# Graph layers over one adjacency matrix: row sums and own features stacked on 128 partitions for one product, in narrow passes

## The chip, the cores and the metric

The kernel runs on one core of one Trainium2 chip. The metric is the device time of a run in microseconds, the median of several runs. TensorE multiplies, VectorE (DVE) and ScalarE (ACT) work element by element, SyncE (SP) issues the large loads, GpSimd (POOL) a few small ones. All data are float32.

## The reference

`x` is 8192 x 64, `adj` 8192 x 8192. Four layers are added to `x`, each on `h = relu(layernorm(x))`; the first multiplies by `adj` twice, so `adj` is gone through five times (five sweeps).

```python
x = x + L0(h)   # twice: h = tanh(concat([adj @ h, h]) @ W[k])       sweeps 1, 2
x = x + L1(h)   # adj @ (h @ weight) + bias                          sweep 3
x = x + L2(h)   # adj @ (h * keep / 0.9),  keep = u >= 0.1           sweep 4
x = x + L3(h)   # deg = adj.sum(1); concat([h, adj @ h / (deg + 1)]) @ W.T   sweep 5
```

## The kernel before, in words

The nodes are cut into 16 blocks of 512, `adj` into 16 x 16 blocks of 1 MB. SP loads blocks into a ring of eight (some are kept or held longer). A *row* is one block of nodes in one sweep: `row.r` counts them from 0 to 79, `row.i` is the block of nodes. Sweeps 1 and 3 go through the rows downwards in the matrix, 2, 4 and 5 upwards. `make_plan` writes the order of the work out by hand; every engine goes through that one list and takes its part:

- A *block* is a product of one block of `adj` with the features of 128 nodes at a time. A `single` or `late` block serves one sweep (`one_product`, 64 output columns: two products of 256 nodes, one to each half of the array's columns). A `double` or `early` block serves two sweeps at once (`two_products`, 128 columns by 512 nodes), so one load is used twice.
- *first* (`take_first`, DVE) moves what `single` blocks and earlier sweeps (`partial`) gathered for the row into `sums`; *doubles* (`take_doubles`) adds what the row's double blocks gave for this sweep, and ACT saves the other half into `partial`. *added* (`take_added`) and *added_both* (`take_both`) add late and early blocks, which use two `spare` banks, into `partial`.
- *turn* (sweeps 1, 2 and 5): ACT puts the row's own features into `own_by_pair`, TensorE transposes them (L656) into a spare bank, ACT copies them to `own_t`.
- *post*: TensorE multiplies `sums` with the sweep's weights (L681) and `own_t` with the own weights (L685); in sweep 4 it only transposes (L679). The weights stand twice in a block-diagonal 128 x 128 matrix, so one product serves two groups of 128 nodes. Then `finish` (DVE) adds to `x` and normalizes for the next sweep; ACT takes the tanh.
- *degree*: `add_degrees` (DVE) sums `adj` blocks as they pass (L844 to L848) and folds a row (L852 to L857). `degrees` (L697) adds the parts up with TensorE; `take_degrees` forms `deg_plus` = degree + 1 and its reciprocal `rdeg`, which sweep 5 uses.

At the end of a sweep the next one can't begin with its own blocks, since its operands come out of the last posts; the plan fills in late blocks there. In sweep 4 blocks of sweep 5 are taken ahead.

Of the kernel before, what the change touches and what calls it, by code (L numbers as in the profile page):

```python
# [61 lines left out]
DEGREES_LATER = (0,)  # L62
# [8 lines left out]
OWN_WEIGHTS = {1: 0, 5: 1, 2: 2}  # L71
CONSTS = 8
# [31 lines left out]
def make_plan():  # L104
# [23 lines left out]
    def row_of(row, post_at, hoisted=False):  # L128
# [13 lines left out]
        if row.sweep == 3 and row.i >= 2 or row.r and ROWS[row.r - 1].sweep == 4 and ROWS[row.r - 1].i in DEGREES_LATER:  # L142
            at[min(2, total)].append(("degree", ROWS[row.r - 1]))
# [10 lines left out]
    def upwards(sweep, beyond):  # L154
# [18 lines left out]
        plan.append(("degree", before))  # L173
# [27 lines left out]
    for row in ROWS[:NB]:  # L201
# [19 lines left out]
        for n, j in enumerate(row.single):  # L221
            plan.append(("block", Block(count[0], row, j, "single", n == 0, n == len(row.single) - 1)))
            count[0] += 1
            if n == (at_first if row.r else NB // 2):
                plan.append(("turn", row))
                if row.r:
                    plan.append(("post", ROWS[row.r - 1]))
            for start, clump in zip(starts, clumps):
                if start == n:
                    for k, js in clump:  # L230
                        early(k, js)
            if row.r and n == min(3, len(row.single) - 1):
                plan.append(("degree", ROWS[row.r - 1]))
# [75 lines left out]
    or b.row.sweep == 4 and b.kind == "double" and b.row.i in DEGREES_LATER  # L309
    or b.row.sweep == 3 and b.kind == "double"]  # L310
DEGREE_ROWS = [row for what, row in PLAN if what == "degree"]


def degree_half(row):

    return 0 if row.sweep == 1 else 1
# [57 lines left out]

def rows_with_own(r):

    return sum(row.own for row in ROWS[: r + 1])
# [7 lines left out]
def kinds_with_banks():  # L385

    found, counts = [], {}
    for what, of in PLAN:
        kind = "added" if what == "added_both" else what
        if kind in ("added", "turn") or what == "degree" and of is DEGREE_ROWS[-1]:  # L390
# [31 lines left out]
def gnn_kernel(nc, adj, x, w_both, w_own, bias, u, identity, ones, out):  # L422
# [5 lines left out]
    with ctx:  # L428
# [14 lines left out]
        partial = sb("partial", [P, NB, 2, HALF])  # L443
        resid = sb("resid", [P, NT, F])
        w_both_sb = sb("w_both_sb", [P, SWEEPS, 2 * F])
        w_own_sb = sb("w_own_sb", [P, 3, 2 * F])
# [4 lines left out]
        sums = sb("sums", [P, 2, HALF])  # L451
        own_t = sb("own_t", [P, 2, HALF])
        own_by_pair = sb("own_by_pair", [P, 2, 2, 2 * F])
        deg_part = sb("deg_part", [P, 2 * BLOCK])
        deg_quarter = sb("deg_quarter", [P, 2, NB, SQUARES])
# [36 lines left out]
        deg_squared = sem("deg_squared")  # L492

# [88 lines left out]
        def _(pool):  # L582
            pool.memset(w_both_sb[:, :, :], 0.0).then_inc(weights_cleared, 1)
            pool.memset(w_own_sb[:, :, :], 0.0).then_inc(weights_cleared, 1)
# [6 lines left out]
        def _(pe):  # L591
# [21 lines left out]
            def single(b):  # L613
                if b.first and b.row.r >= 2:
                    wait_new(first_taken, b.row.r - 1)
# [43 lines left out]
            def post(row):  # L659
# [3 lines left out]
                else:  # L663
                    wait_new(first_taken, row.r + 1)
# [9 lines left out]
                mixed = row.own and row.sweep != SWEEPS  # L674
                to = acc[:, :].rearrange("p (w h k f) -> p w k h f", w=2, h=2, k=2)
                for k in range(2):
                    cut = slice(k * P, (k + 1) * P)
                    if row.sweep == 4:
                        last = nc.tensor.transpose(to[:, 0, k], sums[:, row.r % 2, cut], ident[:, :].rearrange("p (h f) -> p h f", h=2))  # L679
                        continue  # L680
                    last = nc.tensor.matmul(  # L681
                        to[:, 0, k], sums[:, row.r % 2, cut],
                        w_both_sb[:, row.sweep - 1, :].rearrange("p (h f) -> p h f", h=2), start=True, stop=not mixed)
                    if row.own:
                        last = nc.tensor.matmul(  # L685
                            to[:, 0 if mixed else 1, k], own_t[:, row.r % 2, cut],
                            w_own_sb[:, OWN_WEIGHTS[row.sweep], :].rearrange("p (h f) -> p h f", h=2),
                            start=not mixed, stop=True)
                last.then_inc(posted, 1)

            def degrees():

                wait_new(fold_made, 1)
                wait_new(deg_squared, len(DEGREE_ROWS))
                acc = next_spare()
                for part in range(2):
                    last = nc.tensor.matmul(acc[:, 0:NB * SQUARES], fold_sb[:, :],  # L697
                                            deg_quarter[:, part].rearrange("p i b -> p (i b)"), start=part == 0, stop=part == 1)
                last.then_inc(deg_summed, 1)

            for what, of in PLAN:
# [9 lines left out]
                elif what == "degree" and of is DEGREE_ROWS[-1]:  # L711
                    degrees()

        @block.scalar
        def _(act):
# [8 lines left out]
            def pair_own(row):  # L724

                wait_operand(act.wait_ge, row.sweep, row.i)
                own = operand[:, tiles(row.i), half_of(row.half)].rearrange("p (h k) f -> p k h f", k=2)
                nc.scalar.copy(own_by_pair[:, row.r % 2].rearrange("p k (h f) -> p k h f", h=2), own).then_inc(own_paired, 1)
# [4 lines left out]
            act.wait_ge(weights_cleared, 2)  # L733
            for h in range(2):
                part = half_of(h)
                act.dma_start(w_both_sb[part, :, half_of(h)], w_both[part]).then_inc(consts_loaded, 16)
                act.dma_start(w_own_sb[part, 0:2, half_of(h)], w_own[0:F]).then_inc(consts_loaded, 16)
                act.dma_start(w_own_sb[part, 2, half_of(h)], w_own[F:P, 0]).then_inc(consts_loaded, 16)
# [6 lines left out]
            for what, row in PLAN:  # L745
# [3 lines left out]
                if what == "doubles" and row.sweep > 1:  # L749

                    act.wait_ge(blocks_used, used(row, "double"))
                    act.wait_ge(first_taken, row.r + 1)
                    other = half_of(1 - row.half)
                    for h in range(2):
                        last = nc.scalar.copy(partial[half_of(h), row.i, 1 - row.half, :], double_acc[slot][other, nodes_of(h)])  # L755
                    last.then_inc(partial_saved, 1)
                elif what == "turn":
# [5 lines left out]
                    nc.scalar.copy(own_t[:, slot, :], spare[use % 2][:, 0:HALF]).then_inc(own_ready, 1)  # L763
# [21 lines left out]
        def _(dve):  # L785
# [50 lines left out]
            def add_degrees(n, b):  # L836
# [13 lines left out]
                if n + 1 == len(DEGREE_BLOCKS) or DEGREE_BLOCKS[n + 1].row is not b.row:  # L850
# [6 lines left out]
                    nc.vector.reduce_sum(deg_quarter[:, degree_half(b.row), b.row.i, :],  # L857
# [9 lines left out]
            def take_first(row):  # L867

                if row.r >= 2:
                    dve.wait_ge(posted, row.r - 1)  # L870
                to, before = sums[:, row.r % 2, :], partial[:, row.i, row.half, :]
                if row.single:
                    dve.wait_ge(blocks_used, used(row, "single"))
                    got = single_acc[row.r % 2][:, 0:HALF]
# [3 lines left out]
                if not row.single:  # L878
                    nc.vector.tensor_copy(to, before).then_inc(first_taken, 1)
                elif HELD_OVER[row.r]:  # L880
                    nc.vector.tensor_tensor(to, got, before, ALU.add).then_inc(first_taken, 1)  # L881
                else:
                    nc.vector.tensor_copy(to, got).then_inc(first_taken, 1)

            def take_doubles(row):
                dve.wait_ge(blocks_used, used(row, "double"))
                dve.wait_ge(first_taken, row.r + 1)
                own, other = half_of(row.half), half_of(1 - row.half)
                got = double_acc[row.r % 2]
                for h in range(2):  # L890
                    to = sums[half_of(h), row.r % 2, :]
# [149 lines left out]
```

## Time and profile before

| | us |
|---|---|
| median of 3 runs (2344.63 to 2344.77) | 2344.7 |
| the profiled execution | 2345.1 |
| span of its profile | 2343.2 |
| TensorE busy, products | 2303.6 |
| DVE busy | 1073.8 |
| ACT busy | 138.9 |

A profile gives, for each engine, when it worked and what ended its idle time. PE stands for TensorE's products, PEld for its weight loads. A product of float32 stands in it as two passes, each with a weight load. The *chain* is followed back from the last instruction to what released it, and so on; work beside the chain costs nothing. The granted clock of TensorE was 1.00 of its full speed in every stage.

### The profile page before, as it was taken

What the parts mean: (1) busy time and instruction counts of PE and PEld (TensorE: products, weight loads), DVE (VectorE), ACT (ScalarE), POOL (GpSimd) and SP (SyncE); (2) the same over time, 40 slices, a digit from 0 to 9 for tenths busy, and PEclk for the clock granted to TensorE, in tenths of its full rate; (3) what the DMA queues carried; (4) which work ended last, traced back from release to release, by engine and by line L of the source; (5) the groups of instructions that cost most, each with busy time, mean ns of one, the idle gap of its engine ahead of it and who ended that gap; (6) DMA issues with size and microseconds to landing.
All of it is one profiled execution on the core that took longest, in us unless ns stands there. A gap on an engine that the chain in (4) does not pass through costs nothing.

```text
span 2343.2 us, 23661 instructions
## 1 busy us (share of the span) xinstructions
PE 2303.6 (98%) x9540; PEld 1146.1 (49%) x9540; DVE 1073.8 (46%) x2164; ACT 138.9 (6%) x315; POOL 9.9 (0%) x22
## 2 busy tenths in 40 slices
PE   5999999999999999999999999999999999999999
PEld 3454545554555444444444444444445455454466
DVE  7886555655654211100089887887412111000723
ACT  1000000000002221100010000000000000000001
POOL 0000000000000000000000000000000000000000
PEclk9999999999999999999999999999999999999999
DMA  9999999999997788888969888887899999999998
GB/s 384 421 420 420 365 387 375 387 348 388 381 376 295 281 293 296 291 303 301 347 251 355 310 310 309 315 325 261 311 384 387 388 374 389 381 379 375 396 403 351
DMA packets 118492, 820.86 MB, mean 350 GB/s; under 512 B 14448, under 2 KB 18672, under 8 KB 19184
## 3 DMA queue, kind: packets, MB, share of 16 engines
q1 hardware_dynamic: 113904, 814.79, 89.9%
q10 hardware_dynamic: 3712, 2.46, 0.3%
q0 software_dynamic: 768, 2.10, 0.3%
q8 instruction: 76, 1.25, 0.2%
q14 instruction: 32, 0.26, 0.0%
HBM read 817.20 MB, written 2.10 MB: 350 GB/s over the span
## 4 chain that ended last, share of the span: by engine, by line
PE 93%; DMA 4%; DVE 2%; SPq 0%; issue 0%; ACT 0%; DVEq 0%
PE double_acc L632 58%; PE spare L632 12%; PE single_acc L608 11%; PE spare L608 10%; DMA ring<-in_adj 3%; PE natural L681 1%; DMA resid<-in_x 1%; PE natural L685 1%; PE spare L656 1%; DVE centred L811 0%; DVE stats L799 0%; SPq L571 0%; DVE deg_part L848 0%; DVE deg_part L847 0%; DVE moments L802 0%
## 5 line engine op out<-in xcount | busy, mean ns | idle before, releaser
L632 PE MATMUL double_acc<-ring,operand 128*128 128x512 f32 x3136 | 1364.7, 593 | 2.5 <-DVE operand L960 1.6
L632 PEld LDWEIGHTS double_acc<-ring,operand 128*128 128x128 f32 x3136 | 589.0, 190 | 725.2 <-issue 716.9
L892 DVE TENSOR_TENSOR sums<-double_acc,sums 64x256 f32<-64x256 f32 x120 | 50.6, 421 | 706.5 <-PE double_acc L632 705.6
L608 PE MATMUL single_acc<-ring,operand 128*64 128x256 f32 x2624 | 299.6, 383 | 25.6 <-DVE operand L825 23.9
L632 PE MATMUL spare<-ring,operand 128*128 128x512 f32 x680 | 298.9, 595 | 2.2 <-DMA ring<-in_adj 2.2
L848 DVE TENSOR_TENSOR deg_part<-deg_part,ring 128x1024 f32<-128x1024 f32 x214 | 262.2, 1225 | 7.4
L847 DVE TENSOR_TENSOR deg_part<-deg_part,ring 128x1024 f32<-128x1024 f32 x214 | 262.1, 1225 | 7.2
L608 PEld LDWEIGHTS single_acc<-ring,operand 128*64 128x64 f32 x2624 | 183.8, 137 | 144.8 <-DVE operand L825 29.5
L865 DVE TENSOR_TENSOR partial<-spare,partial 64x256 f32<-64x256 f32 (+1 forms) x239 | 101.1, 423 | 311.0 <-PE spare L608 154.1
L608 PE MATMUL spare<-ring,operand 128*64 128x256 f32 x1840 | 204.8, 380 | 0.9 <-DVE partial L865 0.9
L632 PEld LDWEIGHTS spare<-ring,operand 128*128 128x128 f32 x680 | 126.7, 190 | 157.6 <-issue 154.6
L608 PEld LDWEIGHTS spare<-ring,operand 128*64 128x64 f32 x1840 | 130.4, 137 | 79.0 <-issue 16.3
L755 ACT COPY partial<-double_acc 64x256 f32<-64x256 f32 x90 | 32.9, 365 | 1052.6 <-PE double_acc L632 1052.1
L811 DVE TENSOR_SCALAR centred<-resid,moments,rsd 128x64 f32<-128x64 f32 x256 | 62.9, 310 | 2.3
L763 ACT COPY own_t<-spare 128x256 f32<-128x256 f32 x48 | 17.9, 372 | 749.8 <-PE spare L656 687.0
L681 PE MATMUL natural<-w_both_sb,sums 128*128 128x128 f32 x256 | 49.3, 284 | 1.9 <-DVE sums L892 1.9
L681 PEld LDWEIGHTS natural<-w_both_sb,sums 128*128 128x128 f32 x256 | 38.7, 191 | 20.1 <-issue 16.2
L799 DVE BATCH_NORM_STATS2 stats<-resid 128x6 f32<-128x64 f32 x256 | 38.7, 214 | 13.5 <-DMA resid<-in_x 11.9
L722 ACT ACTIVATE sd<-moments,eps 128x4 f32<-128x4 f32 x64 | 18.9, 297 | 345.7 <-DVE moments L802 345.7
L881 DVE TENSOR_TENSOR sums<-single_acc,partial 128x256 f32<-128x256 f32 x40 | 17.0, 424 | 45.7 <-PE single_acc L608 32.2
L685 PE MATMUL natural<-w_own_sb,own_t 128*128 128x128 f32 x192 | 37.1, 275 | 0.0
L844 DVE TENSOR_TENSOR deg_part<-ring 128x1024 f32<-128x1024 f32 x29 | 35.4, 1219 | 0.2
(59 smaller groups left out, 548.6 us busy)
## 6 DMA issues: line engine op xcount, KB each, us to landing
ring<-in_adj SPq DMA_DIRECT2D x756, 1024.0 KB, 7.0
held<-in_adj SPq DMA_DIRECT2D x17, 1024.0 KB, 9.6
resid<-in_x SPq DMA_DIRECT2D x16, 128.0 KB, 16.7
kept<-in_adj SPq DMA_DIRECT2D x2, 1024.0 KB, 11.7
for_layer<-in_u POOLq DMA_DIRECT2D x16, 128.0 KB, 2.4
out_rows<-for_layer ACTq DMA_DIRECT2D x16, 128.0 KB, 7.2
w_both_sb<-in_w_both ACTq DMA_DIRECT2D x2, 80.0 KB, 10.9
w_own_sb<-in_w_own ACTq DMA_DIRECT2D x2, 32.0 KB, 12.5
```

The source lines that it names most:

```text
L608: last = nc.tensor.matmul(acc[half_of(h), 0:HALF], operand[:, b.j * TPB + t, half_of(b.row.half)], stream[:, t, nodes_of(h)], start=b.firs ...
L632: last = nc.tensor.matmul(acc[:, :], operand[:, b.j * TPB + t, :], stream[:, t, :], start=b.first and t == 0, stop=b.last and t == TPB - 1)
L681: last = nc.tensor.matmul(to[:, 0, k], sums[:, row.r % 2, cut], w_both_sb[:, row.sweep - 1, :].rearrange("p (h f) -> p h f", h=2), start=T ...
L685: last = nc.tensor.matmul(to[:, 0 if mixed else 1, k], own_t[:, row.r % 2, cut], w_own_sb[:, OWN_WEIGHTS[row.sweep], :].rearrange("p (h f) ...
L755: last = nc.scalar.copy(partial[half_of(h), row.i, 1 - row.half, :], double_acc[slot][other, nodes_of(h)])
L799: last = nc.vector.bn_stats(stats[:, slot, t, :], values[:, t, :])
L811: last = nc.vector.tensor_scalar(centred[:, t, :], values[:, t, :], moments[:, slot, t, 0:1], rsd[:, t:t + 1], ALU.subtract, ALU.mult)
L844: nc.vector.tensor_tensor(acc, data[:, 0:2 * BLOCK], data[:, 2 * BLOCK:], ALU.add)\
L847: link(nc.vector.tensor_tensor(acc, acc, data[:, 0:2 * BLOCK], ALU.add))
L848: nc.vector.tensor_tensor(acc, acc, data[:, 2 * BLOCK:], ALU.add).then_inc(deg_added, 1)
L865: return nc.vector.tensor_tensor(to, got, to, ALU.add)
L892: last = nc.vector.tensor_tensor(to, got[own, nodes_of(h)], to, ALU.add)
```

## The change

`sums` and `own_t` become one buffer `stack` with 128 partitions: the row's sums on the 64 partitions of its half, its own features on the other 64, for all 512 nodes. The weights stand above each other in `w_stack` (128 x 64). A post is then one product per 64 nodes: eight products of 64 nodes x 64 weight columns, two to each group of 128 nodes, one in each half of the array's columns. Sweep 3 has no own features: its half of the weights is zero. `partial` is laid out in the same way. VectorE's and ScalarE's moves follow the layout: what was 128 x 256 in one operation is 2 of 64 x 256 (`take_first`, `take_added`, the copy of own features), what was 2 of 64 x 256 is one of 64 x 512 (`take_doubles`, the saving of the other half), `take_both` is one of 128 x 512. A row with only double blocks has no `first` any more.

In sweep 5 the own features must not be divided by the degree, so ACT multiplies them by degree + 1 ahead of the product, in four operations, and VectorE's separate addition goes. For that the degrees must be known earlier: rows 0 to 8 sum them in sweep 2, the rest as before, and the product over three parts stands in sweep 4, row 10. In sweep 1 post and turn change places, in sweep 5 all posts that wait stand ahead of the turns.

```diff
-DEGREES_LATER = (0,)
+DEGREES_LATER = (0, 1, 2, 3, 4, 5, 6, 7, 8)
+DEGREES_AT = 10
...
+        if row.sweep == 4 and row.i == DEGREES_AT:
+            at[min(2, total)].append(("degree", row))
...
             if n == (at_first if row.r else NB // 2):
-                plan.append(("turn", row))
                 if row.r:
                     plan.append(("post", ROWS[row.r - 1]))
+                plan.append(("turn", row))
...
-        if row.i in (NB - 1, NB - 2):
+        if row.i == NB - 1:
             steps = [("turn", row), ("post", ROWS[row.r - 1])]
             unposted = []
-        elif row.i % 2:
-            steps = [("post", unposted[0]), ("turn", row), *[("post", of) for of in unposted[1:]], ("turn", ROWS[row.r + 1])]
+        elif row.i == NB - 2 or row.i % 2:
+            steps = [*[("post", of) for of in unposted], ("turn", row)]
             unposted = []
-        if row.i == NB - 1:
-            steps.append(("degree", ROWS[row.r - 1]))
+            if row.i != NB - 2:
+                steps.append(("turn", ROWS[row.r + 1]))
...
     if b.row.sweep == 1 and b.kind == "single" and (b.row.i not in DEGREES_LATER or b.j == b.row.i)
-    or b.row.sweep == 4 and b.kind == "double" and b.row.i in DEGREES_LATER
+    or b.row.sweep == 2 and b.kind == "double" and b.row.i in DEGREES_LATER
     or b.row.sweep == 3 and b.kind == "double"]
...
                 if row.sweep == 4:
+                    to = acc[:, 0:TPB * F].rearrange("p (h k f) -> p k h f", h=2, k=2)
+                    for k in range(2):
+                        last = nc.tensor.transpose(to[:, k], stack[:, row.r % 2, k * P:(k + 1) * P],
+                                                   ident[:, :].rearrange("p (h f) -> p h f", h=2))
+                else:
+                    for t in range(TPB):
+                        for c in range(2):
+                            nodes = slice(t * P + c * F, t * P + (c + 1) * F)
+                            last = nc.tensor.matmul(acc[half_of(c), t * F:(t + 1) * F], stack[:, row.r % 2, nodes],
+                                                    w_stack[:, row.sweep - 1, :], start=True, stop=True)
...
+                if row.sweep == SWEEPS:
+                    act.wait_ge(deg_taken, 1)
+                    for t in range(TPB):
+                        at = (t % 2) * 2 * F + (t // 2) * F
+                        last = nc.scalar.activation(
+                            own_by_pair[:, slot].rearrange("p k f -> p (k f)")[:, at:at + F],
+                            operand[:, row.i * TPB + t, half_of(row.half)], ACT.Copy, scale=deg_plus[:, row.i, t:t + 1])
...
-                    for h in range(2):
-                        last = nc.scalar.copy(partial[half_of(h), row.i, 1 - row.half, :], double_acc[slot][other, nodes_of(h)])
-                    last.then_inc(partial_saved, 1)
+                    nc.scalar.copy(partial[other, row.i, :], double_acc[slot][other, :]).then_inc(partial_saved, 1)
...
-                    nc.scalar.copy(own_t[:, slot, :], spare[use % 2][:, 0:HALF]).then_inc(own_ready, 1)
+                    for h in range(2):
+                        last = nc.scalar.copy(stack[half_of(1 - row.half), slot, nodes_of(h)], spare[use % 2][half_of(h), 0:HALF])
+                    last.then_inc(own_ready, 1)
...
             def take_first(row):
+                if row.double and not row.single:
+                    return
...
+                    for h in range(2):
+                        to = stack[part, row.r % 2, nodes_of(h)]
+                        if HELD_OVER[row.r]:
+                            last = nc.vector.tensor_tensor(to, got[half_of(h), 0:HALF], partial[part, row.i, nodes_of(h)], ALU.add)
...
             def take_doubles(row):
...
+                if row.sweep == 4:
+                    for h in range(2):
+                        last = nc.vector.tensor_tensor(stack[half_of(h), row.r % 2, 0:HALF], got[part, nodes_of(h)],
+                                                       before[:, nodes_of(h)], ALU.add)
+                else:
+                    last = nc.vector.tensor_tensor(stack[part, row.r % 2, :], got[part, :], before, ALU.add)
...
             def take_added(row, number, count):
-                add_to(partial[:, row.i, row.half, :], got, ("added", count, row.sweep) in FRESH).then_inc(added_taken, 1)
+                for h in range(2):
+                    last = add_to(partial[half_of(row.half), row.i, nodes_of(h)], got[half_of(h), 0:HALF],
+                                  ("added", count, row.sweep) in FRESH)
+                last.then_inc(added_taken, 1)
...
             def take_both(row, number, count):
-                for sweep in (1, 2):
-                    for h in range(2):
-                        last = add_to(partial[half_of(h), row.i, sweep - 1, :], got[half_of(sweep - 1), nodes_of(h)],
-                                      ("added", count, sweep) in FRESH)
-                last.then_inc(added_taken, 1)
+                add_to(partial[:, row.i, :], got[:, :], ("added", count, 1) in FRESH).then_inc(added_taken, 1)
...
                 if row.sweep == SWEEPS:
                     dve.wait_ge(posted, row.r + 1)
-                    own = natural[slot][:, TPB * F:2 * TPB * F].rearrange("p (t f) -> p t f", t=TPB)
-                    link(nc.vector.tensor_tensor(value, own, value, ALU.add))
```

## Rows read from the trace of the kernel before

**Rows 1.** The page, part 1: busy us of each engine

```profile
PE 2303.6 (98%) x9540; PEld 1146.1 (49%) x9540; DVE 1073.8 (46%) x2164; ACT 138.9 (6%) x315; POOL 9.9 (0%) x22
```

**Rows 2.** Chain of the whole run: start us, us, what

```profile
147.19 11.51 DMA ring<-in_adj
```

**Rows 3.** Busy us by stage: length, then PE, PEld, DVE, ACT, POOL, clock, DMA, GB/s

```profile
100.00:200.00 100.00, 98.14 (x530) 51.37 (x528) 79.27 (x102) 2.12 (x6) 0.00 (x0) 1.00 1.01 421
...
725.00:1180.00 455.00, 452.89 (x1311) 212.84 (x1311) 67.55 (x297) 72.89 (x126) 1.21 (x2) 1.00 0.83 301
1180.00:1650.00 470.00, 467.51 (x1416) 214.77 (x1414) 385.16 (x601) 15.79 (x46) 7.51 (x14) 1.00 0.83 305
...
2250.00:2300.00 50.00, 50.00 (x442) 34.81 (x440) 17.98 (x70) 6.96 (x21) 0.00 (x0) 1.00 1.01 421
```

**Rows 4.** Chain of 2245 to 2343 us, sweep 5

```profile
2251.98 0.87 PE spare L697 x4
...
2313.03 16.22 DMA ring<-in_adj
...
2338.39 0.44 DVE resid L965
```

**Rows 5.** Chain of 876 to 913 us, sweep 2

```profile
879.61 0.22 PE natural L681 x2
...
880.27 0.22 PE natural L685 x2
880.50 27.47 PE double_acc L632 x64
```

**Rows 6.** Timeline of 16.395 to 16.41 us, sweep 1

```profile
16.40 0.14 PEld L608 LDWEIGHTS single_acc<-ring,operand 128*64 128x64 f32 x2 [1.86 <-DVE operand L825]
16.40 0.44 PE L608 MATMUL single_acc<-ring,operand 128*64 128x256 f32 x2 [1.40 <-DVE operand L825]
```

**Rows 7.** Chain of 110 to 135 us, sweep 1

```profile
118.07 3.45 PE single_acc L608 x32
...
129.65 3.60 PE single_acc L608 x32
```

**Rows 8.** Chain of 1636 to 1690 us, start of sweep 4

```profile
1657.87 3.63 PE double_acc L632 x8
...
1663.75 3.44 PE double_acc L632 x8
```

**Rows 9.** Instructions by line and form: xcount, busy us, mean ns, idle before

```profile
L847 DVE TENSOR_TENSOR deg_part<-deg_part,ring 128x1024 f32<-128x1024 f32 x214 | 262.1, 1225 | 7.2
...
L865 DVE TENSOR_TENSOR partial<-spare,partial 64x256 f32<-64x256 f32 x144 | 60.8, 422 | 155.3 <-PE spare L632 153.5
...
L865 DVE TENSOR_TENSOR partial<-spare,partial 128x256 f32<-128x256 f32 x95 | 40.3, 424 | 155.7 <-PE spare L608 154.1
...
L852 DVE TENSOR_TENSOR deg_part<-deg_part 128x512 f32<-128x512 f32 x32 | 22.1, 692 | 1.1
```

**Rows 10.** Timeline of 721.5 to 742 us, sweep 1 to 2

```profile
724.29 0.49 PE L681 MATMUL natural<-w_both_sb,sums 128*128 128x128 f32 x2 [0.94 <-DVE sums L892]
...
731.40 1.95 PE L608 MATMUL spare<-ring,operand 128*64 128x256 f32 x16 [0.25 <-DVE partial L865]
...
738.74 1.95 PE L608 MATMUL spare<-ring,operand 128*64 128x256 f32 x16 [0.70 <-DVE partial L865]
```

**Rows 11.** Timeline of 1171.5 to 1200 us, sweep 2 to 3

```profile
1192.88 0.42 DVE L864 COPY partial<-spare 128x256 f32<-128x256 f32 x1 [0.94 <-PE spare L608]
...
1193.34 0.42 DVE L881 TENSOR_TENSOR sums<-single_acc,partial 128x256 f32<-128x256 f32 x1
...
1197.89 2.41 PE L632 MATMUL double_acc<-ring,operand 128*128 128x512 f32 x5 [0.98 <-DVE operand L960]
```

**Rows 12.** Timeline of 1649.9 to 1654 us, sweep 3 to 4

```profile
1650.94 1.95 PE L608 MATMUL spare<-kept,operand 128*64 128x256 f32 x16 [0.48 <-DVE partial L865]
...
1653.83 0.44 PE L679 MATMUL natural<-ident,sums 128*128 128x128 f32 x2 [0.94 <-DVE sums L879]
```

More of the change, by code:

```diff
@@ L172, in upwards @@
         plan.append(("first", bottom))
-        plan.append(("degree", before))
         fill_with(fills[1])
@@ L372, in rows_with_doubles, with rows_with_first @@
     return sum(bool(row.double) for row in ROWS[: r + 1])
+def rows_with_first(r):
+    return sum(bool(row.single or not row.double) for row in ROWS[: r + 1])
 def rows_with_own(r):
@@ L389, in kinds_with_banks @@
         kind = "added" if what == "added_both" else what
-        if kind in ("added", "turn") or what == "degree" and of is DEGREE_ROWS[-1]:
+        if kind in ("added", "turn") or what == "degree":
             found.append((kind, counts.get(kind, 0)))
@@ L710, in _ @@
                     {"turn": turn, "post": post}[what](of)
-                elif what == "degree" and of is DEGREE_ROWS[-1]:
+                elif what == "degree":
                     degrees()
@@ L885, in take_doubles @@
+                last.then_inc(first_taken, 1)
             def take_doubles(row):
-                dve.wait_ge(blocks_used, used(row, "double"))
-                dve.wait_ge(first_taken, row.r + 1)
-                own, other = half_of(row.half), half_of(1 - row.half)
+                part, other = half_of(row.half), half_of(1 - row.half)
                 got = double_acc[row.r % 2]
-                for h in range(2):
-                    to = sums[half_of(h), row.r % 2, :]
-                    last = nc.vector.tensor_tensor(to, got[own, nodes_of(h)], to, ALU.add)
+                if row.single:
+                    dve.wait_ge(blocks_used, used(row, "double"))
+                    dve.wait_ge(first_taken, rows_with_first(row.r))
+                    before = stack[part, row.r % 2, :]
+                else:
+                    dve.wait_ge(posted, row.r - 1)
+                    wait_partial(dve.wait_ge, row)
+                    if added_to(row):
+                        dve.wait_ge(added_taken, added_to(row))
+                    dve.wait_ge(blocks_used, used(row, "double"))
+                    before = partial[part, row.i, :]
@@ L893, in take_doubles @@
+                if row.sweep == 4:
+                    for h in range(2):
+                        last = nc.vector.tensor_tensor(stack[half_of(h), row.r % 2, 0:HALF], got[part, nodes_of(h)],
+                                                       before[:, nodes_of(h)], ALU.add)
+                else:
+                    last = nc.vector.tensor_tensor(stack[part, row.r % 2, :], got[part, :], before, ALU.add)
                 last.then_inc(sums_ready, 1)
                 if row.sweep == 1:
-                    for h in range(2):
-                        saved = partial[half_of(h), row.i, 1 - row.half, :]
-                        last = add_to(saved, got[other, nodes_of(h)], ("doubles", row.r, row.sweep + 1) in FRESH)
@@ L898, in take_doubles @@
-                    last.then_inc(partial_added, 1)
+                    add_to(partial[other, row.i, :], got[other, :], ("doubles", row.r, row.sweep + 1) in FRESH)\
+                        .then_inc(partial_added, 1)
             def take_added(row, number, count):
@@ L999, in _ @@
                     finish(of)
-                elif what == "degree" and of is DEGREE_ROWS[-1]:
+                elif what == "degree":
                     take_degrees()
```

97 lines of the change are left out of this document (43 added, 54 removed).

## The prediction

> **What bounds the kernel now.** I read the page's busy times first, then the chain that ended last over the whole run, then the busy times by stage, and last TensorE's order of work around single posts. TensorE is busy for 2303.6 of 2343.2 us [rows 1], and the chain is almost all TensorE blocks, so what TensorE saves is saved, except where a transfer sets the pace. There are two such places. At the start the chain goes through a ring load that lands after 11.5 us and releases TensorE at 158.7 us [rows 2]; the stage 100 to 200 us moves 421 GB/s with its DMA engines full [rows 3]. At the end a ring load of 16.2 us stands in the chain at 2313.0 us [rows 4], and the stage before it runs at 421 GB/s again [rows 3]. A block is 1 MB, so at 421 GB/s it takes 2.49 us, and the single blocks there need only 1.73 us of TensorE (half of what two are shown to take below). Time saved on TensorE before 158.7 us or in sweep 5 is therefore handed back as a longer wait for the next load. Between them (rows 3 of sweep 1 to the end of sweep 4) TensorE sets the pace. Inside that stretch the hand-overs from sweep to sweep are a chain through VectorE, with TensorE waiting (the part on VectorE below).
>
> **A post now.** In sweep 2 a post is eight passes of 128 columns (fp32 runs each product as two passes): from 879.61 to 880.50 us, 0.89 us, 0.11 us a pass [rows 5]. Sweep 1 and 5 posts are the same, sweep 3's are four passes (0.44 us), sweep 4's two transposes (0.22 us, unchanged by the diff).
>
> **A post after.** Sixteen passes of 64 nodes by 64 weight columns, alternating between the two halves of the array's columns. The trace has no such pass. That two halves work side by side is seen: two weight loads and two products of 64 columns start together at 16.40 us [rows 6], and 32 passes of 256 columns take 3.45 us [rows 7], 216 ns for each pair. 512 columns take 3.44/8 = 429 ns [rows 8], 256 take 216, 128 take 110: proportional to columns, with no visible constant. So 64 columns come to 55 ns, in each half eight passes one behind the other: 0.44, say 0.45 us. The bounds are 0.43 us (216/4 a pass) and, if a pass can't go below the shortest in the trace, 8 x 110 = 0.88 us. I take the lower end, since three lengths lie on one line. An own post then saves 0.435 us, a sweep 3 post nothing.
>
> The Trainium skill warns against exactly this cut: "TensorEngine Tiling (Array Packing)", Performance Considerations, says that each matmul has some 60 cycles of overhead and that a tiling factor should not be taken from a dimension that is already small. The passes of this trace show no such constant down to 128 columns; no run here shows 64 yet. By that rule the post would stay near 0.88 us and the change would be slower, which is the first rival below.
>
> **Switching the width.** TensorE pays for going from 128-wide work to 64-wide work and back: 32 passes behind a 128-wide stretch take 3.60 instead of 3.45 us [rows 7], a double block behind 64-wide work 3.63 instead of 3.44 us [rows 8]. That is 0.15 and 0.19 us, 0.35 us for both. Whether the narrow post adds a pair depends on its neighbours in the order:
> - Sweep 1: single, turn, post, early blocks becomes single, post, turn, early. The post joins the 64-wide side, so no pair is added. Thirteen posts lie behind 158.7 us: 13 x 0.435 = -5.7 us.
> - Sweep 2, rows 12 to 1: the post stands between double blocks, and a pair is added: 0.45 + 0.35 = 0.80 against 0.89. Twelve posts: -1.0 us.
> - Sweep 3: most posts follow a single block and precede doubles, so the switch is there anyway. Rows 6, 5 and 4 have no single block; the posts before them gain a pair: 3 x 0.35 = +1.05 us.
> - Sweep 5: posts first, then turns, the same count of switches.
>
> **VectorE.** An addition costs 0.42 us on 64 x 256 as on 128 x 256, and 0.69 us on 128 x 512 [rows 9], so splitting an operation over two halves adds 0.42 us and joining two halves into 64 x 512 (not in the trace; between 0.42 and 0.69, taken at 0.69) saves 0.15. Split are the sums of a row (first) and the late groups (added); joined are the doubles and, with four into one, the early groups. ScalarE's copies are split or joined alike; it is nearly idle. All this lies under TensorE's blocks except at the hand-overs:
> - Sweep 1 to 2: the last post starts 0.15 earlier (TensorE waits 0.94 us for the sums [rows 10]) and, standing next to 64-wide blocks now, is 0.64 shorter with its switch. The late block at 731.40 waits for an addition [rows 10]: +0.43. The chain that ends in the block at 738.74, also released by such an addition [rows 10], gets a post 0.54 shorter and one addition longer: -0.11. Rows 14 and 13 wait for a chain that begins with their post: -0.5 (0.44 and part of a switch) and -0.3 (0.15 + 0.45 against 0.89). Together -1.3 us.
> - Sweep 2 to 3: the first chain gets 0.6 shorter with its post. Then VectorE has a full list: four split operations (+1.7) against 0.94 us of idle [rows 11], the earlier start and 0.15 from the doubles. The block at 1197.89, which waited 0.98 us for its operand [rows 11], comes some 0.6 us later than now, and the next post, exposed between double blocks, adds 0.15 to 0.2. Together +0.8 us.
> - Sweep 3 to 4: -0.35 from sums and post, then additions of late blocks in front of the block at 1650.94 and of the transpose at 1653.83 (+0.85), and the copy ahead of that transpose in two halves (+0.3) [rows 12]: +0.8 us.
>
> **Degrees.** Rows 0 to 8 no longer sum their degrees in sweep 1 (only the diagonal block), nor row 0 in sweep 4; they do it in sweep 2's doubles: 99 blocks of two additions at 1.22 us [rows 9], and nine folds, some 250 us of VectorE. Its cover is sweep 2, where VectorE works 68 of 455 us; it would be 70% busy. Sweep 3 shows VectorE at 385 of 470 us for the same pattern with TensorE at 467.5 [rows 3]. So I cost it at nothing. The tightest row is row 8 with seven blocks: 24 us of TensorE, about as much for VectorE with the finishing of the row before. If that cover is gone, the sums come late; a post asks for them only one double block (3.4 us) after its row, so some 2.5 us are free. Sweep 1 gets VectorE time back that nobody waits for, since there loads or TensorE decide. The product that adds the degrees up now takes three parts, six passes of 256 columns (0.87 us for four now [rows 4], so 1.3 us), and moves from sweep 5, where it was hidden by loads, into sweep 4: +1.3 us. The new wait of ScalarE for the degrees ahead of sweep 5's own features is met hundreds of us before; behind it stand only the turns of sweep 5. VectorE's waits in the doubles are those that its dropped copy had.
>
> **The ends.** At the start fewer weight bytes travel: -0.3 us at most. In sweep 5 loads decide until the last one; behind it two posts between the last stall and the last blocks are shorter (-0.9), the last posts too (-0.45), two additions of VectorE at 0.44 [rows 4] go (-0.85), one split adds 0.42: -1.8 us.
>
> **Sum.** -5.7 - 1.0 + 1.05 - 1.3 + 0.8 + 0.8 + 1.3 - 0.3 - 1.8 = -6.1 us. The profiled execution took 2345.1 us, 0.4 above the median of the runs, so 2339.0 us for such an execution and 2338.6 us for the median.
>
> **Rivals.**
> - *A pass has a floor, or the two halves take turns on passes so short.* Place: the 46 posts of sweeps 1 to 3 on the path. At 110 ns a pass in each half (or 55 ns with no overlap) an own post costs 0.88 as before and a sweep 3 post 0.88 instead of 0.44: +13 and +7 us on the sum, 2358 us. It decides from where 46 x 8 passes eat 6.1 us: 17 ns more a pass, 72 ns. For it: no pass under 108 ns stands in the trace. Against: the straight line through three lengths. Slower; chance 0.10.
> - *VectorE gives it back.* The late degree sums of sweep 2 hold the sums by 0.5 us beyond their slack in nine rows (+4.5), or the split additions meet more late blocks than the three hand-overs. 2340 to 2346 us, around 2343. For it: the tight row 8. Against: sweep 3. Chance 0.24.
> - *The switch costs nothing around so short a post* because the drain of 55 ns passes is short. Sweeps 2 and 3 keep 5 us more: 2333.5 us. Against: the cost is seen on both sides of every block. Chance 0.08.
> - The sum as worked out: 0.58, from 2335.5 to 2341.5 us.
>
> **Numbers.** 0.2%, about what a measurement here tells from no change, is 4.7 us: faster is below 2340.0. The forecast lies only 1.4 us inside. Of its 0.58 I count 0.47 as faster; with the cheap switch 0.55, and 0.03 of the second rival: 0.58 faster, 0.32 same, 0.10 slower. The range 2333 to 2346 us leaves out the first rival and little else.
>
> **What would show it.** In the profile after: products of the post line at 55 ns spacing, a sweep 1 post near 0.45 us; double blocks of 3.63 us behind sweep 2's posts; VectorE at 70% in sweep 2 and less in sweep 1 with TensorE unchanged; the degrees at 1.3 us near 1700 us; a longer wait for loads in sweep 5. The forecast is wrong if passes come at 70 ns or more, if posts of sweep 2 wait for sums, or if loads in sweep 5 turn out not to be the limit (then 7 us more are gained).

## The result, and the profile after

| | before | changed |
|---|---|---|
| median of 9 executions each | 2344.63 us | 2338.63 us |
| lowest and highest | 2344.39 to 2344.97 | 2337.70 to 2339.41 |
| span of the profiled execution | 2343.2 us | 2337.0 us |

The ratio of the times is 0.9973, with a 95% interval of 0.9964 to 0.9981: 6.0 us less, or 0.27%. That is clear of zero. Whether it is also beyond the 0.2% below which the prediction speaks of "same" stays open by a hair: the interval begins at 0.19% less. TensorE was busy for 12.6 us less than in [rows 1], VectorE for 7 us less, ScalarE for 22 us more. The page of the changed kernel, part 1:

```profile
PE 2291.0 (98%) x10118; PEld 1131.9 (48%) x10118; DVE 1066.8 (46%) x2066; ACT 161.4 (7%) x366; POOL 9.5 (0%) x22
```

TensorE gave up twice what the span did; the rest came back as idle time. The windows by stage (the columns are those of [rows 3]) show the moved degree sums: VectorE falls from 79 to 19 us between 100 and 200 us and is busy for 314 of 453 us in sweep 2, 69%, where it was 68 of 455.

```profile
100.00:200.00 100.00, 98.42 (x560) 51.97 (x558) 19.49 (x30) 3.04 (x8) 0.00 (x0) 1.00 1.01 421
717.00:1170.00 453.00, 449.68 (x1448) 206.54 (x1445) 314.28 (x492) 75.10 (x127) 1.21 (x2) 1.00 0.82 303
...
2246.00:2300.00 54.00, 53.73 (x590) 36.52 (x588) 20.56 (x78) 18.84 (x63) 0.00 (x0) 1.00 1.02 420
```

The chain from 120 to 200 us answers [rows 2, 7, 8]: a load still releases TensorE, now at 156.9 us, and a post of sweep 1 next to 64-wide work (172.80) takes 0.46 us.

```profile
138.98 3.63 PE single_acc L611 x32
142.60 0.02 issue
142.62 14.24 DMA ring<-in_adj
156.86 0.04 issue
156.90 3.70 PE spare L635 x8
...
169.35 3.45 PE single_acc L611 x32
172.80 0.46 PE natural L687 x16
```

The chain around a post of sweep 2 answers [rows 5]: 0.62 us with the switch into narrow work, and the doubles behind it 27.66 us where they took 27.47, so 0.19 for the switch back.

```profile
870.75 0.62 PE natural L687 x16
871.36 27.66 PE double_acc L635 x64
```

### The profile page after: what moved, and what is told of

The parts are those of the page before. It is cut to its first block, busy times and chain, and to the rows that moved or that the text cites. A ratio compares the mean times of both kernels' runs of the same rounds, so it can differ in the third digit from the quotient of the medians.

```text
span 2337.0 us, 24750 instructions
## 1 busy us (share of the span) xinstructions
PE 2291.0 (98%) x10118; PEld 1131.9 (48%) x10118; DVE 1066.8 (46%) x2066; ACT 161.4 (7%) x366; POOL 9.5 (0%) x22
## 4 chain that ended last, share of the span: by engine, by line
PE 92%; DMA 5%; DVE 2%; SPq 0%; issue 0%; ACT 0%; DVEq 0%
PE double_acc L635 58%; PE spare L635 12%; PE single_acc L611 11%; PE spare L611 9%; DMA ring<-in_adj 4%; PE natural L687 1%; DMA resid<-in_x 1%; PE spare L659 1%; DVE centred L822 0%; DVE stats L810 0%; DVE partial L878 0%; SPq L574 0%; SPq L581 0%; DVE moments L813 0%; PE natural L681 0%
## 5 line engine op out<-in xcount | busy, mean ns | idle before, releaser
L925 DVE TENSOR_TENSOR stack<-double_acc,partial 64x256 f32<-64x256 f32 x30 | 12.8, 427 | 319.5 <-PE double_acc L635 319.3
L765 ACT COPY partial<-double_acc 64x512 f32<-64x512 f32 x45 | 26.0, 579 | 1051.7 <-PE double_acc L635 1051.7
L928 DVE TENSOR_TENSOR stack<-double_acc,stack 64x512 f32<-64x512 f32 x26 | 17.7, 682 | 128.6 <-PE double_acc L635 128.5
L904 DVE TENSOR_TENSOR stack<-single_acc,partial 64x256 f32<-64x256 f32 x80 | 33.6, 420 | 51.4 <-issue 34.9
L784 ACT ACTIVATE operand<-natural 128x256 f32<-128x256 f32 x16 | 6.1, 383 | 643.3 <-PE natural L687 643.3
L687 PEld LDWEIGHTS natural<-w_stack,stack 128*64 128x64 f32 x1024 | 37.9, 138 | 22.8 <-issue 13.2
L928 DVE TENSOR_TENSOR stack<-double_acc,partial 64x512 f32<-64x512 f32 x19 | 13.1, 690 | 73.3 <-PE double_acc L635 73.2
L810 DVE BATCH_NORM_STATS2 stats<-resid 128x6 f32<-128x64 f32 x256 | 38.7, 214 | 12.1 <-DMA resid<-in_x 10.3
L877 DVE COPY partial<-spare 128x512 f32<-128x512 f32 (+1 forms) x19 | 11.5, 607 | 70.3 <-PE spare L635 68.9
```

Source lines behind the costliest of these rows:

```text
L687: last = nc.tensor.matmul(acc[half_of(c), t * F:(t + 1) * F], stack[:, row.r % 2, nodes], w_stack[:, row.sweep - 1, :], start=True, stop=True)
L765: nc.scalar.copy(partial[other, row.i, :], double_acc[slot][other, :]).then_inc(partial_saved, 1)
L810: last = nc.vector.bn_stats(stats[:, slot, t, :], values[:, t, :])
L904: last = nc.vector.tensor_tensor(to, got[half_of(h), 0:HALF], partial[part, row.i, nodes_of(h)], ALU.add)
L928: last = nc.vector.tensor_tensor(stack[part, row.r % 2, :], got[part, :], before, ALU.add)
```

## The experiments

Shifts of single places below are differences between the start of one block of TensorE in two traces. A change of the changed kernel is meant unless the text says otherwise. Each batch of variants ran beside the kernel before, which had medians of 2344.7 to 2345.0 us there; the changed kernel itself was not run again beside them. Four variants whose profiled spans lie within 0.3 us of the changed kernel's (2336.7 to 2337.2 against 2337.0) have medians of 2339.3 to 2339.6 us, so differences under some 1 us of the median say nothing.

**The halves one after the other.** Same sixteen products, other order.

```
-                    for t in range(TPB):
-                        for c in range(2):
+                    for c in range(2):
+                        for t in range(TPB):
```

> The changed kernel with one edit: the eight products of a post are issued half after half (four to the lower half of the array's columns, then four to the upper) and not alternately. If a post is short because the two halves work side by side on passes of 55 ns, and only work issued next to each other does, sixteen passes now follow each other: 0.88 instead of 0.45 us. 45 posts of sweeps 1 to 3 stand where TensorE sets the pace: 45 x 0.43 = +19.5 us, some +1 us more behind the last loads: 2359 us (the first rival's time). Rival: TensorE finds the work of the idle half itself, or the passes are short for another reason: no change, 2338.6 us.

Measured: 2351.08 us, ratio to before 1.0028 [1.0018, 1.0038]. The order alone costs 12.5 us, more than the whole change brought. The chain around the post shown above, in this kernel:

```profile
876.65 0.90 PE natural L687 x16
877.55 27.66 PE double_acc L635 x64
```

0.28 us more for a post, and 45 posts on the path make 12.6. So the gain is the two halves working side by side. It isn't the 0.44 us that taking full turns would cost: in the records the second half's first pass starts 0.29 us after the first half's first, while the first half's last three passes start at 0.34, 0.40 and 0.46 us. TensorE thus begins on the idle half some three passes before the first half's work has all been started. The theory holds, its price for this order was set too high.

**The turn ahead of the post in sweep 1,** so that the post stands between 128-wide products.

```
+                plan.append(("turn", row))
                 if row.r:
                     plan.append(("post", ROWS[row.r - 1]))
-                plan.append(("turn", row))
```

> The changed kernel with the old order in sweep 1, turn before post. The post then stands between two 128-wide pieces and brings a pair of switches of its own in each row. By the forecast's 0.35 us a pair and 13 rows behind the first loads: +4.6 us, 2343.2 us. Rival: the switch costs nothing around so short a post, or the drain is hidden: 2338.6 us.

Measured: 2342.91 us, ratio 0.9993 [0.9984, 1.0002], span 4.4 us longer than the changed kernel's: 0.34 us for each of thirteen rows, and the blocks of TensorE shift by that much in each row. This is the price of one more pair of switches, and it refutes the rival in which a switch costs nothing around so short a post.

**Four blocks of sweep 5 more taken ahead, into sweep 4.** Sweep 5 then has that much less to wait for.

```
-AHEAD = 6.0
+AHEAD = 10.0
```

> The changed kernel with four more blocks of sweep 5 taken ahead into sweep 4 (AHEAD 10 instead of 6). If loads set the pace in sweep 5, each moved block takes a load of 2.49 us out of it and adds 1.73 us of TensorE to sweep 4: 4 x 0.76 = -3 us, 2335.6 us. Rival: TensorE sets the pace in sweep 5: 2338.6 us; or sweep 4 runs out of loads (least lead of a load there 1.8 us): 2340 us or more.

Measured: 2335.15 us, ratio 0.9960 [0.9945, 0.9975]. The same edit made to the kernel before:

> The kernel before, with four more blocks of sweep 5 taken ahead (AHEAD 10 instead of 6), the edit that gave the changed kernel 3.5 us. If the change's savings in sweep 5 were handed back as waits for loads, the kernel before, whose TensorE waited for loads there only some 2 us in all, can win at most that: -1 to -2 us, 2343 us. Rival: loads decide in sweep 5 of both alike: -3.5 us, 2341.2 us.

Measured: 2343.16 us, ratio 0.9993 [0.9984, 1.0002], 1.8 us under the kernel before in the same batch. TensorE's waits for ring loads in sweep 5 (columns: us in total, times, longest), of the changed kernel, then with four blocks more, then of the kernel before; before with four more shows none there.

```profile
PE single_acc L611 <- DMA ring<-in_adj: 5.3, 8, 0.9
```

```profile
PE single_acc L611 <- DMA ring<-in_adj: 2.3, 4, 0.7
```

```profile
PE single_acc L608 <- DMA ring<-in_adj: 1.3, 2, 0.8
```

So the change gave some of its gain back to the loads of sweep 5, as forecast: with four blocks more on both sides it is worth 8.0 us (2343.16 against 2335.15) instead of 6.0.

**Sweep 3's posts without a single block of their own, put at the switch.**

```
-        row_of(row, 1)
+        row_of(row, 1 if row.single else 0)
```

> The changed kernel with the posts that sweep 3's rows without a single block carry issued ahead of the row's first double block, next to the late block, and not behind it (rows 6 to 3). The pair of switches of the posts of rows 5, 4 and 3 goes (3 x 0.37 us measured after the change) and the post of row 2 no longer stands alone between double blocks (about 0.3): -1.4 us, 2337.2 us. Rival: the sums come late there, since VectorE folds degrees just before, and the post waits for them: no gain or up to +1 us.

Measured: 2339.45 us, ratio 0.9977 [0.9968, 0.9986], span 2337.0, as the changed kernel. The rival was right. The timeline of this kernel at the second of the four moved posts, VectorE and TensorE (start us, us, engine, operation, and in brackets the idle time before and what ended it):

```profile
1208.06 0.69 DVE L870 TENSOR_REDUCE deg_quarter<-deg_part 128x16 f32<-128x512 f32 x1
1208.66 0.67 DVE L928 TENSOR_TENSOR stack<-double_acc,partial 64x512 f32<-64x512 f32 x1
1209.37 0.86 DVE L878 TENSOR_TENSOR partial<-spare,partial 64x256 f32<-64x256 f32 x2
1209.39 0.69 PE L687 MATMUL natural<-w_stack,stack 128*64 128x64 f32 x16 [0.98 <-DVE stack L928]
```

VectorE folds the degrees of the row first; the post, now one double block earlier, waits 0.98 us for its sums. The first moved post waits 0.85 us in the same way, the last two don't wait. What the switches give is lost to these two waits.

**More small packets at the start.** The change loads its weights in fewer packets; this adds 640 packets of 256 bytes that nothing reads.

```
-CONSTS = 7
+CONSTS = 8
...
+        w_pad = sb("w_pad", [P, SWEEPS, 2 * F])
...
+            act.dma_start(w_pad[:, :, 0:F], w_both[:, :, :]).then_inc(consts_loaded, 16)
```

> The changed kernel with one more constant loaded at the start, ahead of the others: 640 pieces of 256 bytes that nothing uses, so that about as many small pieces travel as before the change. In the traces the first loads land 1.05 us earlier after the change, all of it won within the first 30 us. If the fewer and smaller weight loads are the cause, it goes: +1.0 us, 2339.6 us, and the landings of loads 20 to 40 lie within 0.2 us of those before. Rival: VectorE's relief in sweep 1 or chance is the cause: no change, 2338.6 us.

Measured: 2339.41 us, ratio 0.9977 [0.9968, 0.9986], span 2336.7. Inconclusive by the time. In the traces the 20th ring load lands at 65.82 us before, 64.78 changed, 65.61 here, and the block that [rows 2] releases starts at 158.75, 156.90 and 157.54 us. The padding thus takes back 0.6 us (the block) to 0.8 us (the 20th load). The eight variants with the changed kernel's own start have the block between 156.45 and 158.14 us, seven of them by 156.96; in the eighth, one gap between two loads near 56 us is 1.3 us longer than in those. That the weights' packets are the cause of this part is likely, and with such gaps not shown.

**VectorE made busier, at the hand-overs and elsewhere.** One more copy of 64 x 256 per late group, into a buffer that nothing reads: first in the 18 groups of the three hand-overs (`FILLED`), then in the other 80 late groups (`not in FILLED`).

```
             def take_added(row, number, count):
...
+                if (row.sweep, row.i) in FILLED:
+                    nc.vector.tensor_copy(extra[half_of(0), :], got[half_of(0), 0:HALF])
```

> The changed kernel with one more VectorE copy of 64 x 256 (0.42 us, into a buffer nobody reads) in the taking of each late group that fills a hand-over (rows 8 to 15 of sweep 2, 3 to 6 of sweep 3, 10 to 15 of sweep 4). If split operations are on the path there, about seven of these 18 copies are: +3.0 us, 2341.6 us. Rival: they lie beside the waits for operands: under +0.8 us.

Measured: 2343.82 us, ratio 0.9996 [0.9987, 1.0005]: +5.2 us, more than expected.

> The same copy in the taking of all other late groups (sweep 2's behind sweep 1's rows, sweep 4's behind sweep 3's, all of sweep 5's). If VectorE is covered by blocks outside the hand-overs, nothing: 2338.6 us within 0.8. Rival: VectorE's longer operations cost TensorE time wherever they stand (banks come free later): +0.1 us or more for each of some 80 groups, +8 us.

Measured: 2339.64 us, ratio 0.9980 [0.9971, 0.9989], span +0.2 us. More than four times the work costs nothing beyond the noise where TensorE's blocks cover it. The extra cost of the first has a second cause, which the TensorE timeline of that kernel and its windows show (1 us each; the granted clock stands third from the end):

```profile
733.42 2.65 PE L614 MATMUL spare<-ring,operand 128*64 128x256 f32 x16 [2.27 <-DVE partial L881]
736.01 0.69 PE L662 MATMUL spare<-ident,own_by_pair 128*128 128x128 f32 x2
736.49 4.32 PE L638 MATMUL double_acc<-ring,operand 128*128 128x512 f32 x8
```

```profile
733.40:734.40 1.00, 0.98 (x10) 0.83 (x12) 0.97 (x3) 0.00 (x0) 0.00 (x0) 1.00 1.44 254
734.40:735.40 1.00, 1.00 (x9) 0.68 (x6) 0.30 (x1) 0.00 (x0) 0.00 (x0) 0.56 0.54 188
735.40:736.40 1.00, 1.00 (x6) 0.40 (x3) 0.29 (x1) 0.00 (x0) 0.00 (x0) 0.50 0.97 410
...
737.40:738.40 1.00, 1.00 (x3) 0.47 (x2) 0.00 (x1) 0.38 (x2) 0.00 (x0) 0.74 0.70 254
```

Behind a wait of 2.27 us the granted clock goes to 0.50, the lower level (1.2 of 2.4 GHz), for some 3 us: the late block takes 2.65 us instead of 1.95, the double 4.32 instead of 3.70, the transposes 0.69 instead of 0.44. That is 1.6 of the 5.1 us that this execution lost behind its start. The three executions of it with a mean clock of 1.000 took 2341.99 to 2342.75 us, close to the forecast of 2341.6: the extra 3.5 us are some eight of the 18 copies.

**The degree sums back in sweep 1,** for all rows that can be there, without the rest.

```
-DEGREES_LATER = (0, 1, 2, 3, 4, 5, 6, 7, 8)
+DEGREES_LATER = (0,)
```

> The changed kernel with the degrees of rows 1 to 8 summed in sweep 1 again and only row 0's in sweep 2. The forecast costs the move at nothing on both sides, since loads or TensorE decide in sweep 1 and VectorE has room in sweep 2: 2338.6 us within 0.8. Rival: VectorE's relief in sweep 1 let the first loads be issued earlier (part of the 1.8 us that the start gained): +1 us or more. Other rival: the degree sums of sweep 2 hold its posts up: -1 us or more.

Measured: 2339.31 us, ratio 0.9977 [0.9968, 0.9986], span +0.2 us. VectorE is busy for 102 us in sweep 2 instead of 314: moving some 210 us of its work between the sweeps changes nothing that the time can tell. The block that [rows 2] releases starts at 157.41 us, 0.5 us later than in the changed kernel and later than in seven of eight variants with its start, so the first rival stays possible for a part of the start.

**A faster version: four blocks ahead and the degrees' product later,** behind the second late group that follows sweep 4's last row.

```
-AHEAD = 6.0
+AHEAD = 10.0
...
-        if row.sweep == 4 and row.i == DEGREES_AT:
-            at[min(2, total)].append(("degree", row))
...
+            if i == 0:
+                behind[0] += 1
+                if behind[0] == 2:
+                    plan.append(("degree", ROW_OF[4, 0]))
```

> The changed kernel with AHEAD 10 and the product of the degrees moved from sweep 4's row 10 to behind the second group of late blocks after sweep 4's last row, where loads decide. If the 1.3 us of that product are hidden there: 1.3 us below the run with AHEAD 10 alone (2335.15), 2333.9 us. Rival: with four blocks ahead TensorE has no wait left that covers it: 2335.2 us.

Measured: 2334.59 us (2334.35 to 2335.81), ratio 0.9957 [0.9945, 0.9970]. It beats both kernels, by 10 us and by 4. Against four blocks alone (2335.15) it gains too little to be told from none. With eight and twelve blocks more than the change:

> The same with AHEAD 14, eight blocks ahead. TensorE still waited some 3 us for loads in sweep 5 with AHEAD 10; each of four blocks takes 0.76 us of that away, less the 1.3 us of the degrees: -1.5 us more, 2332.4 us. Rival: sweep 4 runs out of loads (least lead 2.4 us with AHEAD 10): 2334 us or more.

> The same with AHEAD 18, twelve blocks ahead. If TensorE sets the pace in sweep 5 by then, nothing more: within 0.8 us of AHEAD 14. Rival: loads still decide there: -3 us against AHEAD 14; or sweep 4 waits for loads: +1 us or more.

Measured: 2336.84 us, ratio 0.9967 [0.9955, 0.9980], and 2338.50 us, ratio 0.9972 [0.9961, 0.9983]. Both slower than the version with four, and both forecasts missed: that of eight by 4.4 us, and with twelve the gap of 1.7 us has a cause that no rival named. TensorE no longer waits for a load, neither in sweep 5 nor in sweep 4, so that the rival "sweep 4 runs out of loads" is not the cause. The waits of VectorE and TensorE in sweep 5 with eight more, from 2230 us on, and two pieces of the chain that ended last:

```profile
DVE for_layer L1003 <- DMA out_rows<-for_layer: 19.3, 8, 3.3
...
PE single_acc L613 <- DVE stack L906: 3.8, 3, 2.4
```

```profile
2274.50 7.92 DMA out_rows<-for_layer
...
2284.28 1.95 PE single_acc L613 x16
...
2292.72 6.93 DMA out_rows<-for_layer
```

The changed kernel shows 10.3 us in 5 waits for out_rows, and no such piece in its chain. With fewer blocks left in sweep 5, its rows follow each other faster than the two result buffers come free: a store takes 7 to 8 us (7.92 and 6.93 in this chain), with the loads beside it at 420 GB/s. VectorE waits for a buffer, the sums of the next row queue behind it, and TensorE waits for the sums. The wait for loads has become a wait for stores. With twelve more the same stands at 2305.51 us (7.94), and the block behind it, after a wait of 3.35 us, runs at a granted clock of 0.50 and takes 3.34 us instead of 1.95.

## Why the prediction came out as it did

The forecast for the median was 2338.6 us and it is 2338.63. That it fits so closely is luck: two of its nine terms were well off, by -1.5 and +0.9 us, and their errors partly cancel. The measured column adds up the shifts of TensorE's blocks.

| term | forecast | measured, us |
|---|---|---|
| start, to 158 us | -0.3 | -1.8 |
| sweep 1, 13 posts | -5.7 | -5.6 |
| hand-over 1 to 2 | -1.3 | -1.0 |
| sweep 2, 12 rows | -1.0 | -1.0 |
| hand-over 2 to 3 | +0.8 | +0.9 |
| sweep 3, three posts | +1.05 | +1.1 |
| sweep 3, its last nine rows | 0 | +0.2 |
| hand-over 3 to 4 | +0.8 | +1.7 |
| degrees' product | +1.3 | +1.3 |
| sweep 5 and tail | -1.8 | -1.9 |
| sum | -6.1 | -6.1 (span: -6.2) |

**The narrow pass.** Right. In the records the passes of one half start 58 ns apart (55 forecast), a post is 0.46 us beside 64-wide work (0.45). The Trainium skill, "TensorEngine Tiling (Array Packing)", Performance Considerations, warns against taking a tiling factor from a dimension that is already small; here the trace disagrees, and the measurement decides. The 0.88 us that the prediction read out of it doesn't follow from its figure: 60 cycles at 2.4 GHz are 25 ns, and eight passes of 55 + 25 ns would be some 0.64 us, an estimate from that page's 60 cycles. No added constant of that size shows at 64 columns (58 ns against 55). The first rival had the right condition in one respect: where the order of issue keeps the halves from running together, the kernel is slower than before (2351 us, where that rival had 2358).

**The switch.** Right in size and place: 0.16 and 0.19 us in sweep 2, 0.34 for a pair in sweep 1's test, 0.36 for each of sweep 3's three posts. It agrees with the same page of the Trainium skill, Tiling Modes, Key Properties, by which a change of tiling mode drains TensorE. The third rival is out.

**VectorE and the degrees.** Right that sweep 2 covers the sums: TensorE waited for the doubles' sums twice in the whole run, 0.8 us each in the hand-overs 1 to 2 and 3 to 4, and in no row between. So late sums in sweep 2, the heart of the second rival, are out. The timeline of TensorE from 1163 us on shows what did come late at the hand-over from sweep 2 to 3:

```profile
1177.66 3.70 PE L635 MATMUL double_acc<-ring,operand 128*128 128x512 f32 x8 [1.11 <-DVE operand L993]
...
1183.35 0.69 PE L687 MATMUL natural<-w_stack,stack 128*64 128x64 f32 x16
1183.97 3.70 PE L635 MATMUL double_acc<-ring,operand 128*128 128x512 f32 x8
1189.19 3.70 PE L635 MATMUL double_acc<-ring,operand 128*128 128x512 f32 x8 [1.53 <-DVE operand L993]
```

The block at 1189.19 is that of [rows 11], which waited 0.98 us: its wait is 0.55 us longer, and against the end of sweep 2 it comes 0.7 us later, where 0.6 was forecast.

**The hand-over 3 to 4 was mis-sized:** +0.8 forecast, +1.7 measured. The timeline there, TensorE's waits and the VectorE work in front of them:

```profile
1643.05 1.85 DVE L878 TENSOR_TENSOR partial<-spare,partial 64x256 f32<-64x256 f32 x4
1644.06 1.95 PE L611 MATMUL spare<-kept,operand 128*64 128x256 f32 x16 [1.20 <-DVE partial L878]
...
1647.69 0.44 PE L681 MATMUL natural<-ident,stack 128*128 128x128 f32 x2 [1.68 <-DVE stack L896]
...
1657.29 0.86 DVE L878 TENSOR_TENSOR partial<-spare,partial 64x256 f32<-64x256 f32 x2 [0.92 <-PE spare L611]
1658.18 0.42 DVE L983 TENSOR_TENSOR resid<-natural,resid 128x256 f32<-128x256 f32 x1
...
1661.60 3.70 PE L635 MATMUL double_acc<-ring,operand 128*128 128x512 f32 x8 [0.56 <-DVE operand L988]
```

The first two are the places of [rows 12], where TensorE waited 0.48 and 0.94 us before: 0.72 and 0.74 us more, and with the 0.3 us gained ahead of them +1.1 where +0.8 was forecast. The third, worth 0.5 us, was overlooked: the finish of a post (L983 and what follows it) stands in VectorE's queue behind a split addition that is 0.43 us longer, and the double block that needs its operand waits 0.56 us where before it did not wait. The failed step is the list of two exposed places in this hand-over; a third, 14 us behind the second, was taken as covered. That the hand-overs are short of VectorE time, and the other stages not, is what the extra copies showed.

**The start was mis-sized:** "-0.3 us at most" became -1.8. The first 30 us gave some 1.0 us, of which the test with padding took back 0.6 to 0.8. The rest comes from one pause in the stream of loads: in the trace of before two ring loads land 3.44 us apart near 121 us, where 2.49 is usual, and in the changed kernel's none does. The pause is hardly chance: the kernel before with AHEAD 10 shows it at the same load (3.42 us), and no variant of the changed kernel does. The diff does bear on that stretch: it takes the degree sums out of sweep 1, and a load into the ring has to wait until VectorE has summed the block that it replaces. The waits of SP's issues from 60 to 160 us, before and changed, the two longest of the whole list each (us in total, times, longest):

```profile
SPq L576 <- DVE deg_part L848: 57.2, 23, 4.0
SPq L578 <- PE spare L632: 23.1, 9, 3.5
```

```profile
SPq L581 <- PE spare L635: 40.1, 11, 6.4
SPq L581 <- PE single_acc L611: 38.4, 25, 3.3
```

So the prediction's step "VectorE time back that nobody waits for" was wrong: SP waited for it. Whether that made the pause stays open, since the load had been issued 16.7 us before it landed. With the degree sums back in sweep 1 the waits for VectorE return (49.1 us in 22), but the pause near 121 us doesn't; two shorter ones stand near 72 and 95 us instead (2.76 and 2.91 us). Another candidate are fetches of instructions, which the profile counts on the same DMA engines: three stand within half a microsecond of 120 us in the trace of before, and three again in that of before with AHEAD 10, none in the changed kernel's between 117.5 and 121.6 us. The queues of that stretch, before (packets, MB, share):

```profile
q8 instruction: 1, 0.02, 1.6%
q14 instruction: 2, 0.02, 1.1%
```

"At most" was an overstatement: it counted bytes, and the loads came earlier by more than their bytes.

**The ends of sweep 5** came out as said, with loads setting the pace (TensorE's waits for them rose from 1.3 to 5.3 us). The last loads in the changed kernel's chain, 16.26 us at 2288.22 and 18.49 at 2306.51, answer [rows 4]:

```profile
2288.22 16.26 DMA ring<-in_adj
...
2306.51 18.49 DMA ring<-in_adj
...
2326.99 0.93 PE natural L687 x32
```

The last line shown is two posts in 0.93 us; two of before took 1.78 by [rows 5].

## What to carry to other kernels

Products as narrow as these were worth issuing only with an order that alternates between the halves of the array; the same products, half by half, turned a gain of 6 us into a loss of 6. Count each place where the width switches (0.35 us a pair here) as an operation of its own, and put a narrow post beside narrow blocks. Where one engine is idle for most of a stage, don't conclude that it has room at the stage's seams: there about half of the additional operations reached the path, and a longer wait can cost TensorE its clock on top.

## What the runs showed of the hardware that was not expected

TensorE reaches some three 64-column passes ahead into the idle half: the second half's first pass starts at 0.29 us, the first half's last three at 0.34, 0.40 and 0.46 us, in the trace of the halves one after the other. The granted clock fell to 0.50 for some 3 us behind single waits of 2.27 and 3.35 us, and not behind the 1.68 and 1.53 us of the changed kernel. But the length of the wait alone doesn't decide: it stayed at 1.00 behind 2.36 us (eight blocks more, block at 2301.51 us) and 2.43 us (turn ahead of the post, at 36.0 us). A store of results issued beside loads at 420 GB/s took 7 to 8 us, so two result buffers decided once rows came faster than that.
